# Four graph layers on 64 graphs: the table that sets each engine's order is remade

## The chip, the cores and the metric

The kernel runs on one core of a Trainium2 chip. The metric is device time in microseconds (us) of one execution; lower is better. The core's engines each take their own instructions strictly one after another and are tied only by semaphores: PE (TensorE: matmuls; its weight loads, PEld, overlap them), DVE (VectorE), ACT (ScalarE), POOL (GpSimd) and SP (SyncE, which here only issues DMAs).

## The reference

64 graphs of 128 nodes with 128 features each pass four layers, with a residual and a layer norm after each. All graphs are independent of each other.

```python
x = _layernorm(x + _L0_gnn_ref(x, adj, ...))   # graph attention, masked softmax, elu
x = _layernorm(x + _L1_gnn_ref(x, adj, ...))   # q/k/v attention, then two swish + layernorm + linear steps
x = _layernorm(x + _L2_gnn_ref(x, mask, adj, ...))  # gated relational convolution
x = _layernorm(x + _L3_gnn_ref(x, adj, ...))   # graph attention with 4 heads
```

In layer 2 only relation 1 occurs in these inputs; a flag found at run time from the largest entry of `adj` decides whether a block for other relations is run, and it is skipped.

## The kernel before

**Groups.** Four graphs make a group, 16 groups in all, numbered k = 0 to 15. One group is a chain of some 75 dependent steps that passes from engine to engine: matmuls and transposes on PE, copies out of PSUM, exponentials and tanh on ACT, maxima, norm statistics and gates on DVE, residual sums and the root of each norm on POOL. The last layer treats the four graphs of a group one after another in two pairs ("heads", steps `h_z` to `h_out`): the graphs 0 and 2 in the group's own PSUM bank, 1 and 3 in a shared odd bank.

**What limits overlap.** There are CHAINS = 6 sets of work tiles and own PSUM banks; group k uses set c = k mod 6, so `own_bank3` serves groups 3, 9 and 15, and group k can begin (step `l0_valp`, L1129) only when group k - 6 has given its last heads result (`h_out`). Input tiles come in LOADS = 4 sets (k mod 4), the odd banks and the e_ tiles in SHARED = 2 (k mod 2).

**What sets the order.** Every engine's program is written as generators, one per group (and one per graph for the heads), that yield a step's name ahead of its instructions. `interleave` always advances the generator with the smallest due time, and the due times are the tables `AT` (for each step 16 numbers, one per group) and `AT_FIRST` (the preparation and the scan for the flag). The numbers are used for nothing else: they are a ranking, and no engine waits for one. An instruction that must wait holds up everything behind it on its engine.

**Names.** PE: L1129 is a group's first step (`l0_valp`); L1136, L1138, L1140 are `l0_z`; L1069 is a transpose of any layer; L1080 with L1077 is a projection with bias; L1223, L1224 are `h_z`, L1229 the heads' transposes and L1236 their last matmuls (`h_pv`); L1033 to L1051 are the preparation of the weights. DVE: L673, L679, L680 make the masks from `adj`, L539 to L566 are the preparation. POOL: L826 makes a further mask, L812 is the root in each norm. SP: L480, L485, L489 load a group's xT, adj and x, L493 stores the result, L500 loads `adj` again for the scan. On PE each f32 matmul shows as two MATMUL records in the trace, a transpose or a bf16 matmul as one; so a group's L1129 is four matmuls in the order and x8 in the trace.

Of the kernel before, what the change touches and what calls it, by code (L numbers as in the profile page):

```python
# [1278 lines left out]
```

## Time and profile before

| | |
|---|---|
| runs, median (lowest to highest) | 522.71 us (522.22 to 526.16), 3 runs |
| the profiled execution | 523.12 us, its span 521.3 us |
| granted TensorE clock, mean | 0.941 of full speed |
| PE busy | 456.0 us, 87%, 3255 matmul records |
| PEld busy | 389.6 us, 75% |
| DVE busy | 409.6 us, 79% |
| ACT busy | 370.5 us, 71% |
| POOL busy | 334.8 us, 64% |

The span runs from the first to the last instruction; 1.8 us of the execution lie around it. No engine is busy all the time, and PE comes nearest. The chain that ended last is put down to PE for 38% of the span, DVE 26%, ACT 16%, POOL 12%, so it passes through all engines.

### The profile page before, as it was taken

How to read it: one execution, taken by the hardware profiler on the slowest of the kernel's cores; microseconds unless marked ns; L12 is line 12 of the kernel's file. 1: busy time of each engine (PE TensorE's matmuls, PEld its weight loads, DVE VectorE, ACT ScalarE, POOL GpSimd, SP SyncE). 2: the span in 40 equal slices, each digit the busy share in tenths (PEclk: the TensorE clock that was granted, in tenths of full speed). 3: DMA queues.
4: the chain of work that ended last, by engine and by line, in shares of the span. 5: the costliest groups of instructions: out<-in, count | busy, mean ns of one | idle time of the engine just before them, and what ended most of it. 6: DMA issues, size and time to landing. Idle time of an engine off the chain costs nothing.

```text
span 521.3 us, 9536 instructions
## 1 busy us (share of the span) xinstructions
PE 456.0 (87%) x3255; PEld 389.6 (75%) x3255; DVE 409.6 (79%) x980; ACT 370.5 (71%) x1070; POOL 334.8 (64%) x427
## 2 busy tenths in 40 slices
...
GB/s 324 166 176 208 122 43 1 23 2 2 62 22 62 21 62 63 22 81 2 41 41 1 43 2 2 22 1 22 23 0 21 3 22 1 2 22 1 21 21 20
DMA packets 12446, 23.41 MB, mean 45 GB/s; under 512 B 1504, under 2 KB 1760, under 8 KB 12384
## 3 DMA queue, kind: packets, MB, share of 16 engines
...
HBM read 18.43 MB, written 4.19 MB: 43 GB/s over the span
## 4 chain that ended last, share of the span: by engine, by line
PE 38%; DVE 26%; ACT 16%; POOL 12%; issue 4%; DMA 3%; SPq 1%; DVEq 0%; ACTq 0%; POOLq 0%
PE own_bank L1080 6%; POOL rstd L812 6%; DVE stats L624 4%; PE odd_bank L1236 4%; PE own_bank L1069 4%; PE own_bank L1236 4%; ACT pr L1009 3%; ACT qT L1009 3%; PE odd_bank L1229 2%; PE own_bank L1191 2%; DVE res L754 2%; DVE h_nmax L766 2%; ACT pr L912 2%; PE own_bank L1087 2%; DMA adj<-adj_in 2%
## 5 line engine op out<-in xcount | busy, mean ns | idle before, releaser
L812 POOL TENSOR_TENSOR rstd<-veps,half_pow 128x4 f32<-128x4 f32 x112 | 119.8, 1070 | 6.4
L808 POOL TENSOR_SCALAR veps<-stats 128x4 f32<-128x4 f32 x80 | 20.2, 253 | 77.1 <-DVE stats L624 76.9
L906 ACT ACTIVATE xT<-own_bank 128x512 f32<-128x512 f32 x80 | 47.4, 605 | 20.5 <-PE own_bank L1069 20.5
L826 POOL TENSOR_SCALAR one_m<-adj 128x512 bf16<-128x512 int32 x16 | 33.7, 2104 | 30.1 <-PE odd_bank L1224 15.7
L1009 ACT ACTIVATE pr<-sc,h_nmax 128x128 f32<-128x128 f32 x128 | 40.9, 397 | 8.3 <-DVE h_nmax L766 7.7
L624 DVE BATCH_NORM_STATS2 stats<-t 128x6 f32<-128x256 f32 x96 | 36.0, 417 | 8.8 <-POOL t L851 8.8
L1009 ACT ACTIVATE qT<-val,h_nmax 128x128 f32<-128x128 f32 x128 | 40.6, 392 | 0.0
L851 POOL TENSOR_TENSOR t<-t,res 128x512 f32<-128x512 f32 x16 | 20.7, 1293 | 28.6 <-DVE t L772 28.5
L1236 PE MATMUL odd_bank<-h,xT 128*128 128x33 f32 x256 | 37.0, 293 | 0.4 <-ACT xT L1013 0.4
L1087 PE MATMUL own_bank<-val,pT 128*128 128x128 f32 x256 | 35.3, 283 | 1.9 <-ACT pT L906 1.9
L1236 PEld LDWEIGHTS odd_bank<-h,xT 128*128 128x128 f32 x256 | 36.0, 216 | 0.9 <-ACT xT L1013 0.5
L624 DVE BATCH_NORM_STATS2 stats<-sc 128x6 f32<-128x256 f32 x96 | 35.6, 415 | 1.5 <-POOL sc L796 1.2
L1080 PEld LDWEIGHTS own_bank<-w,xT 128*128 128x128 f32 x256 | 35.1, 199 | 2.1 <-issue 0.3
L1236 PE MATMUL own_bank<-h,pT 128*128 128x33 f32 x256 | 34.9, 283 | 0.2 <-ACT pT L1013 0.2
L1087 PEld LDWEIGHTS own_bank<-val,pT 128*128 128x128 f32 x256 | 32.2, 196 | 3.8 <-ACT pT L906 2.6
L1080 PE MATMUL own_bank<-w,xT 128*128 128x128 f32 x256 | 35.0, 281 | 0.0
L1236 PEld LDWEIGHTS own_bank<-h,pT 128*128 128x128 f32 x256 | 33.7, 205 | 1.4 <-ACT pT L1013 0.5
L1229 PE MATMUL own_bank<-cst,pr 128*128 128x128 f32 x128 | 22.1, 300 | 11.2 <-ACT pr L1009 10.9
L1005 ACT ACTIVATE sc<-own_bank 128x512 f32<-128x512 f32 x32 | 19.2, 601 | 16.5 <-PE own_bank L1224 16.5
L1077 PE MATMUL own_bank<-bias_parts,ones_h 128*128 128x512 bf16 x64 | 25.6, 400 | 4.2 <-ACT xT L906 2.2
L906 ACT ACTIVATE val<-own_bank 128x512 f32<-128x512 f32 x32 | 19.4, 610 | 13.1 <-PE own_bank L1129 8.3
L906 ACT ACTIVATE t<-own_bank 128x512 f32<-128x512 f32 x32 | 19.1, 601 | 13.1 <-PE own_bank L1080 12.8
...
## 6 DMA issues: line engine op xcount, KB each, us to landing
...
```

The lines of the kernel that those rows point to most:

```text
L624: last = v.bn_stats(stats[u.c][:, half, :, :].rearrange("p a s -> p (a s)"), src[:, HALF * half:HALF * half + HALF, :].rearrange("p g k -> ...
L812: g_.tensor_tensor(rstd[c][:], veps[c][:], half_pow[:], ALU.pow).then_inc(S[norm + "_rstd"], 1)
L826: g_.tensor_scalar(one_m1[c][:], adj[l][:], 1.0, -1.0, ALU.is_equal, ALU.add).then_inc(S["one_mask"], 1)
L851: g_.tensor_tensor(t1[c][:], t1[c][:], res[c][:], ALU.add).then_inc(S["l3_res"], 1)
L906: nc.scalar.activation(dst, src, func, **kw).then_inc(S[name], 1)
L1009: last = nc.scalar.activation(h_pr[c][d][:, h, :], h_sc[c][d][:, h, :], ACT.Exp, bias=h_nmax[c][:, d, h:h + 1])
L1069: last = t.transpose(cut(u.own, g), src[u.c][:, g, :], ident)
L1077: t.matmul(quarters(bank), ones_h[:], bias_parts[:, bias, :].unsqueeze(1).broadcast_to(wide), start=True, stop=False, skip_group_check=True)
L1080: last = t.matmul(cut(bank, g), xT[u.c][:, g, :], weights, start=bias is None and g == 0, stop=g == PER_GROUP - 1, skip_group_check=True)
L1087: last = t.matmul(cut(u.own, g), pT[u.c][:, g, :], val[u.c][:, g, :], start=True, stop=True)
L1229: last = t.transpose(cut(z, h), h_pr[c][d][:, h, :], ident)
L1236: last = t.matmul(z[:, h * HS:(h + 1) * HS], h_pT[c][d][:, h, :], h3[c][:, g, h, :], start=True, stop=True)
```

## The change

Only the numbers in `AT` and `AT_FIRST` are replaced, in all their rows. Every instruction, wait, tile and operand is the same; what changes is the order in which each engine takes them. Two lines of the diff:

```diff
-    "l0_z": (14.17, 16.19, 19.46, 24.96, 28.7, 34.31, 126.72, 150.7, 177.56, 187.36, 212.93, 246.32, 271.44, 326.83, 338.98, 356.27),
+    "l0_z": (8.45, 16.76, 19.18, 27.54, 39.23, 49.43, 132.37, 151.44, 163.86, 214.23, 219.08, 233.2, 279.42, 297.2, 326.99, 368.7),
```

PE at the start of the program, in its order of before. `own_bank0` is group 0, `own_bank1` group 1, `own_bank2` group 2; the odd banks hold the preparation's products here.

```order
L1021 MATMUL odd_bank0<-first 128x256
L1129 MATMUL own_bank0<-first,x0T0 128x128 x4
L1129 MATMUL own_bank1<-first,x0T1 128x128 x4
L1033 MATMUL odd_bank0<-cst,work 128x128 x4
L1035 MATMUL odd_bank1<-work,cst 128x128
L1035 MATMUL odd_bank1<-w1a,cst 128x128
L1035 MATMUL odd_bank1<-work,cst 128x128 x2
L1129 MATMUL own_bank2<-first,x0T2 128x128 x4
```

And the same place of PE in the order of the change.

```order
L1021 MATMUL odd_bank0<-first 128x256
L1129 MATMUL own_bank0<-first,x0T0 128x128 x4
L1136 MATMUL own_bank0<-x0T0,w12 128x512
L1138 MATMUL own_bank0<-w12,x0T0 128x128 x4
L1140 MATMUL own_bank0<-pos_m10,big_gat 128x512
L1033 MATMUL odd_bank0<-cst,work 128x128 x4
L1035 MATMUL odd_bank1<-work,cst 128x128
L1035 MATMUL odd_bank1<-w1a,cst 128x128
L1035 MATMUL odd_bank1<-work,cst 128x128 x2
L1129 MATMUL own_bank1<-first,x0T1 128x128 x4
L1129 MATMUL own_bank2<-first,x0T2 128x128 x4
```

Group 0's second step (L1136 to L1140) moved ahead of the preparation, and group 1's first step moved behind it. On DVE the three mask operations of group 0 (L673, L679, L680) moved with it, from behind the preparation's L539 to L566 to ahead of them. On SP the load of x0T0 for group 4, which waits for group 0's `l0_z`, moved from behind group 3's loads of adj and x to ahead of them.

PE where group 15, the last, begins, in the order of before (banks 0 to 5 hold groups 12, 13, 14, 15, 10, 11).

```order
L1087 MATMUL own_bank1<-val1,pT1 128x128 x4
L1205 MATMUL own_bank4<-e_part0,diag2 128x128
L1077 MATMUL odd_bank0<-bias_parts,ones_h 128x512
L1080 MATMUL odd_bank0<-w3,xT4 128x128 x4
L1069 MATMUL own_bank0<-cst,sc0 128x128 x4
L1129 MATMUL own_bank3<-first,x0T3 128x128 x4
L1077 MATMUL own_bank0<-bias_parts,ones_h 128x512
L1080 MATMUL own_bank0<-w1,xT0 128x128 x4
```

And where it begins in the order of the change.

```order
L1236 MATMUL odd_bank1<-h33,xT3 128x33 x4
L1205 MATMUL own_bank5<-e_part1,diag1 128x128
L1205 MATMUL own_bank4<-e_part0,diag2 128x128
L1077 MATMUL odd_bank0<-bias_parts,ones_h 128x512
L1080 MATMUL odd_bank0<-w3,xT4 128x128 x4
L1129 MATMUL own_bank3<-first,x0T3 128x128 x4
L1205 MATMUL own_bank5<-e_part1,diag2 128x128
L1077 MATMUL odd_bank1<-bias_parts,ones_h 128x512
L1080 MATMUL odd_bank1<-w3,xT5 128x128 x4
```

Group 15's first step now follows the last step of group 9 (`own_bank3`, h33, the first row here) by four rows, and group 10 (`own_bank4`) and group 11 (`own_bank5`) stand at the same step of layer 3 at that point, where in the order of before group 11 is behind it. Counted in matmul records of PE over the whole order (two per f32 matmul, one per transpose or bf16 matmul, the skipped block left out: 3255 in all, as in the trace), the places of the groups' first and last matmuls are these:

| group | first, before | first, change | still to come after its last, before | after its last, change |
|---|---|---|---|---|
| 0 | 2 | 2 | 2545 | 2478 |
| 3 | 99 | 107 | 2071 | 1978 |
| 6 | 751 | 797 | 1486 | 1361 |
| 9 | 1192 | 1396 | 872 | 687 |
| 10 | 1398 | 1413 | 675 | 478 |
| 11 | 1602 | 1562 | 496 | 319 |
| 12 | 1806 | 1911 | 318 | 228 |
| 13 | 2113 | 2055 | 131 | 123 |
| 14 | 2303 | 2261 | 56 | 52 |
| 15 | 2406 | 2579 | 0 | 0 |

Between the last matmul of a group and the first of the next group in the same bank stand, added up over the ten hand-overs, 442 records before and 301 in the change; the hand-over from group 3 to group 9 alone is 8 before and 119 in the change.

## Rows read from the trace of the kernel before

**Rows 1.** The page: busy time, share of the span and instructions of an engine.

```profile
PE 456.0 (87%) x3255; PEld 389.6 (75%) x3255; DVE 409.6 (79%) x980; ACT 370.5 (71%) x1070; POOL 334.8 (64%) x427
```

**Rows 2.** Busy time by stretch: length, engines with instruction counts, granted clock, DMA share, GB/s.

```profile
131.54:368.90 237.36, 225.02 (x1657) 196.10 (x1656) 196.19 (x464) 186.04 (x541) 170.95 (x213) 0.95 0.10 32
368.98:392.60 23.62, 22.86 (x176) 19.46 (x175) 21.28 (x48) 20.76 (x62) 16.68 (x24) 1.00 0.03 12
392.60:417.20 24.60, 23.39 (x181) 20.12 (x180) 20.53 (x48) 22.34 (x69) 16.36 (x23) 1.00 0.04 13
417.20:447.60 30.40, 27.03 (x179) 23.69 (x179) 22.80 (x58) 19.28 (x52) 20.07 (x28) 0.83 0.03 10
447.60:478.40 30.80, 25.06 (x187) 20.98 (x188) 23.04 (x52) 19.36 (x49) 14.32 (x20) 1.00 0.03 11
478.40:513.30 34.90, 23.87 (x133) 18.59 (x132) 17.08 (x43) 17.41 (x44) 9.25 (x13) 0.76 0.04 16
```

**Rows 3.** Timeline of PE: start, length, operation; hand-over to group 6, groups 14 and 15.

```profile
129.67 1.06 PE L1236 MATMUL odd_bank<-h,xT 128*128 128x33 f32 x8
...
131.54 1.06 PE L1129 MATMUL own_bank<-first,x0T 128*128 128x128 f32 x8
...
355.58 1.06 PE L1129 MATMUL own_bank<-first,x0T 128*128 128x128 f32 x8
...
368.98 1.06 PE L1129 MATMUL own_bank<-first,x0T 128*128 128x128 f32 x8
...
491.05 1.06 PE L1236 MATMUL odd_bank<-h,xT 128*128 128x33 f32 x8
...
511.31 1.90 PE L1236 MATMUL odd_bank<-h,xT 128*128 128x33 f32 x8
```

**Rows 4.** Timeline of SP's queue: the last store.

```profile
518.68 0.33 SPq L493 DMA_DIRECT2D out<-res  x1
```

**Rows 5.** Busy time by stretch around two falls of the granted clock; columns as above.

```profile
217.00:227.00 10.00, 7.17 (x51) 5.45 (x49) 8.26 (x18) 6.26 (x18) 8.17 (x12) 1.00 0.33 105
227.00:241.00 14.00, 13.07 (x59) 12.17 (x60) 7.78 (x20) 7.44 (x22) 7.83 (x10) 0.51 0.08 21
241.00:251.00 10.00, 10.00 (x77) 8.55 (x76) 6.27 (x16) 8.44 (x22) 7.41 (x8) 1.00 0.01 2
...
432.00:442.00 10.00, 9.23 (x38) 7.79 (x39) 6.46 (x18) 4.27 (x9) 6.18 (x10) 0.50 0.00 0
```

**Rows 6.** Timeline of PE at the start; in brackets the idle time before and its end.

```profile
6.49 2.08 PE L1129 MATMUL own_bank<-first,x0T 128*128 128x128 f32 x8 [1.27 <-DMA x0T<-xT_in]
11.22 2.08 PE L1129 MATMUL own_bank<-first,x0T 128*128 128x128 f32 x8 [2.66 <-DMA x0T<-xT_in]
13.10 1.91 PE L1033 MATMUL odd_bank<-cst,work 128*128 128x128 f32 x8
...
18.50 1.10 PE L1136 MATMUL own_bank<-x0T,w 128*128 128x512 f32 x2
...
20.55 1.02 PE L1136 MATMUL own_bank<-x0T,w 128*128 128x512 f32 x2
```

**Rows 7.** Timeline of DVE at the start.

```profile
10.11 0.28 DVE L539 TENSOR_SCALAR w1a<-work,cols 128x128 f32<-128x128 f32 x1 [5.72 <-DMA bias_f<-biases_in]
...
15.96 0.40 DVE L673 TENSOR_SCALAR pos_m<-adj 128x512 bf16<-128x512 int32 x1
...
23.25 0.42 DVE L673 TENSOR_SCALAR pos_m<-adj 128x512 bf16<-128x512 int32 x1
```

**Rows 8.** Timeline of POOL at the start.

```profile
7.42 1.95 POOL L826 TENSOR_SCALAR one_m<-adj 128x512 bf16<-128x512 int32 x1 [6.35 <-DMA adj<-adj_in]
```

**Rows 9.** Timeline of SP's queue: group 3's adj load, and group 4's xT load.

```profile
7.22 0.43 SPq L485 DMA_DIRECT2D adj<-adj_in  x1
...
20.74 0.33 SPq L480 DMA_DIRECT2D x0T<-xT_in  x1
```

More of the change, by code:

```diff
@@ L137 @@
-    "masks": (13.54, 14.53, 17.6, 19.79, 45.47, 49.79, 91.76, 108.15, 120.49, 146.77, 178.9, 203.47, 239.7, 269.07, 297.41, 308.43),
[4 rows of a table removed]
-    "na_stats": (32.57, 34.06, 44.02, 60.09, 70.4, 89.83, 155.77, 178.15, 220.03, 224.05, 242.08, 276.73, 290.41, 356.65, 368.9, 386.23),
-    "na_x": (35.41, 37.59, 47.5, 62.98, 75.75, 107.83, 157.99, 180.89, 222.45, 226.87, 245.57, 279.92, 292.63, 358.88, 371.34, 388.45),
[4 rows of a table removed]
-    "nb_stats": (52.93, 54.97, 69.65, 82.28, 107.07, 150.4, 190.85, 215.66, 250.5, 257.58, 280.25, 313.25, 341.83, 382.26, 397.68, 412.77),
@@ L161 @@
-    "l3_rhs": (100.84, 108.87, 138.21, 162.12, 182.52, 213.1, 242.85, 281, 304.87, 321.84, 350.28, 375.55, 401.97, 434.43, 441.99, 464.61),
-    "l3_lhs": (101.58, 109.28, 138.63, 162.54, 183.65, 213.52, 243.27, 281.42, 306.14, 322.85, 350.69, 376.2, 402.63, 435.07, 442.6, 465.03),
[4 rows of a table added]
+    ),
+    "pos_mask": (8.01, 14.69, 16.93, 17.94, 35.65, 38.86, 39.23, 39.59, 61.67, 67.77, 141.92, 160.89, 171.23, 222.37, 229.23, 246.56),
+    "masks": (8.34, 16.26, 17.27, 21.27, 49.73, 54.87, 97.46, 112.29, 115.78, 147.07, 180.39, 192.6, 245.51, 255.55, 274.28, 321.35),
[4 rows of a table added]
@@ new lines @@
+    "na_stats": (32.65, 38.11, 42.97, 49.07, 64.23, 76.9, 157.79, 169.82, 187.61, 235.57, 244.85, 254.7, 299.41, 313.7, 342.23, 384.48),
+    "na_x": (35.24, 41.17, 45.07, 51.79, 67.44, 83.3, 160.04, 171.89, 189.68, 238.85, 249.38, 258.98, 301.94, 318, 346.03, 386.69),
[4 rows of a table added]
+    "nb_stats": (56.77, 66.12, 71.57, 86.05, 86.71, 106.75, 191.45, 202.05, 224.86, 265.47, 277.15, 286.78, 323.74, 338.58, 364.79, 404.93),
+    "nb_x": (59.23, 68.74, 73.66, 91.54, 95.42, 111.6, 193.55, 204.63, 227.96, 271.29, 280.33, 288.89, 327.5, 340.94, 369.53, 407.33),
@@ new lines @@
+    "n1_gated": (65.52, 74.86, 80.46, 100.78, 102.41, 130.21, 204.03, 210.84, 233.56, 288.29, 294.07, 298.09, 335.86, 349.21, 375.72, 412.82),
+    "nc_stats": (66.78, 75.57, 81.17, 101.75, 106.09, 131.39, 205.08, 211.55, 234.91, 289.81, 294.78, 300.67, 336.57, 350.48, 376.43, 413.53),
+    "nc_x": (70.02, 78.16, 84.26, 104.36, 111.96, 134.46, 208.77, 214.87, 239.18, 291.88, 298.69, 306.36, 339.24, 353.67, 378.59, 416.12),
+    "nd_stats": (76.24, 82.64, 93.42, 110.94, 121.48, 141.17, 213.35, 220.45, 244.17, 302.55, 303.21, 314.37, 351.47, 357.71, 386.03, 423.21),
@@ new lines @@
+    "nd_x": (79.43, 87.38, 96.43, 113.8, 124.14, 143.58, 216.41, 222.73, 247.24, 306.69, 307.73, 319.54, 355.48, 360.71, 389.05, 426.28),
+    "ne_stats": (81.98, 90.28, 99.34, 122.14, 129.55, 146.41, 221.11, 226.7, 254.04, 309.14, 310.77, 325.15, 359.75, 364.13, 392.48, 428.72),
+    "ne_x": (85.22, 93.08, 101.42, 129.22, 132.68, 148.63, 223.79, 229.97, 256.24, 312.12, 317.43, 331.58, 361.98, 366.2, 394.55, 431.28),
+    "l2_v": (92.34, 100.04, 110.19, 142.84, 156.36, 170.48, 234.16, 239.82, 271.62, 318.8, 342.89, 346.37, 377.84, 393.23, 402.37, 438.89),
@@ new lines @@
+    "l2_res": (94.7, 103.64, 112.99, 144.74, 158.46, 174.64, 236.27, 242.09, 273.56, 320.63, 346.99, 348.49, 379.67, 399.07, 406.61, 440.72),
+    "nf_stats": (95.75, 105.43, 115.03, 145.66, 159.38, 175.47, 237.59, 243.5, 275.07, 322.15, 347.83, 349.81, 380.5, 399.97, 412.16, 441.55),
+    "nf_x": (98.16, 109.86, 117.66, 149.98, 161.78, 177.54, 240.57, 246.23, 278.48, 324.6, 351.14, 352.13, 383.03, 402.04, 414.29, 443.62),
+    "l3_rhs": (104.75, 119.63, 127.55, 167.78, 179.43, 200.64, 250.61, 253.08, 297.41, 340.26, 366.53, 370.3, 396.56, 418.39, 430.61, 450.24),
@@ L163 @@
+    "l3_lhs": (105.09, 121.14, 128.88, 169.48, 179.85, 200.98, 251.19, 253.7, 297.75, 340.6, 368.61, 370.64, 396.89, 418.93, 430.95, 450.57),
     "h_leaky": (
[4 rows of a table removed]
[4 rows of a table added]
     ),
     "h_max": (
[4 rows of a table removed]
[4 rows of a table added]
     ),
     "h_rs": (
[4 rows of a table removed]
[4 rows of a table added]
     ),
     "h_out": (
[4 rows of a table removed]
-    ),
-    "ng_stats": (123.92, 137.45, 161.37, 185.91, 206.68, 237.75, 266.96, 302.75, 331.62, 349.52, 374.37, 400.15, 427.1, 455.68, 468.76, 484.57),
-    "ng_x": (127.83, 140.2, 163.61, 189.05, 209.17, 240.42, 269.78, 305.29, 333.92, 351.75, 378.66, 403.38, 430.84, 458.98, 470.99, 486.8),
@@ L213 @@
-    "ng_centred": (127.76, 139.61, 163.52, 188.64, 208.84, 239.91, 269.12, 304.91, 333.78, 351.68, 378, 403.23, 430.43, 458.48, 470.92, 486.73),
-    "ng_y": (128.55, 140.34, 164.25, 189.37, 209.64, 241.87, 269.91, 305.63, 334.51, 353.63, 379.29, 403.96, 431.16, 459.2, 471.64, 487.45),
-    "load_xT": (0.87, 5.24, 7.86, 10.49, 16.39, 18.35, 21.63, 27.98, 30.87, 36.65, 128.88, 152.87, 179.73, 189.53, 215.1, 248.49),
-    "load_adj": (1.75, 6.12, 8.74, 11.36, 17.26, 19.23, 22.5, 28.86, 46.35, 50.55, 130.68, 153.74, 180.6, 191.32, 215.97, 249.36),
@@ L217 @@
-    "load_x": (2.62, 6.99, 9.61, 12.23, 32.61, 34.9, 42.63, 58.57, 69.37, 88.79, 155, 176.55, 212.77, 223.58, 241.95, 276.73),
-    "store": (129.76, 141.11, 165.02, 190.4, 210.41, 242.82, 270.69, 306.41, 335.28, 354.4, 380.07, 404.73, 431.93, 459.98, 472.42, 488.23),
[4 rows of a table added]
+    ),
+    "ng_stats": (128.22, 147.88, 163.33, 195.07, 210.18, 228.48, 277.82, 293.41, 326.1, 367.94, 395.89, 417.64, 429.95, 445.86, 457.92, 472.07),
+    "ng_x": (130.81, 150.89, 166.53, 197.14, 212.25, 231.75, 281.34, 295.48, 329.28, 371.02, 397.97, 419.72, 432.99, 448.25, 459.99, 474.14),
@@ new lines @@
+    "one_mask": (5, 11.29, 13.39, 17.58, 19.7, 22.91, 118.24, 135.41, 152.59, 182.36, 197.66, 218.79, 266.43, 283.05, 314.6, 356.21),
+    "l0_res": (30.27, 35.3, 40.77, 47.7, 61.38, 74.97, 155.27, 167.27, 184.3, 233.67, 243.52, 250.84, 297.8, 312.34, 340.62, 383.15),
+    "na_veps": (33.39, 38.85, 43.74, 49.81, 64.97, 79.37, 158.54, 170.56, 188.35, 236.92, 247.76, 256.05, 300.15, 316.55, 342.97, 385.22),
+    "na_rstd": (33.65, 39.11, 44, 50.07, 65.23, 79.63, 158.8, 170.82, 188.61, 237.69, 248.02, 256.82, 300.41, 316.93, 343.23, 385.48),
@@ new lines @@
+    "na_y": (34.72, 40.18, 45.07, 51.14, 66.3, 82.1, 159.87, 171.89, 189.68, 238.89, 250.26, 257.89, 301.61, 318.95, 344.3, 386.55),
+    "xb_ready": (36.56, 42.48, 45.72, 52.23, 69.96, 87.72, 162.98, 172.54, 190.33, 240.48, 252.09, 259.42, 303.2, 320.11, 346.48, 388.4),
+    "nb_veps": (57.51, 66.88, 72.31, 87.29, 87.5, 108.21, 192.19, 202.79, 225.6, 266.21, 278.28, 287.52, 326.03, 339.32, 366.14, 405.67),
+    "nb_rstd": (57.8, 67.17, 72.59, 90.21, 93, 109.43, 192.48, 203.08, 225.88, 268.37, 279.26, 287.81, 326.43, 339.61, 367.59, 405.96),
@@ new lines @@
+    "nb_y": (58.87, 68.37, 73.66, 91.41, 94.78, 111.02, 194.72, 204.15, 228.32, 269.44, 281.86, 288.88, 327.63, 341.87, 369.37, 407.03),
+    "nc_veps": (68.18, 76.32, 81.91, 102.49, 107.44, 132.62, 205.82, 212.77, 235.65, 290.55, 296, 301.42, 337.32, 351.83, 377.17, 414.28),
+    "nc_rstd": (68.95, 76.58, 82.91, 102.75, 108.42, 133.39, 206.08, 213.56, 235.91, 290.81, 296.79, 302.19, 337.58, 352.6, 377.43, 415.05),
+    "nc_y": (71.21, 77.78, 86.71, 103.82, 110.44, 134.46, 207.15, 214.76, 237.11, 293.05, 299.06, 304.46, 338.65, 353.8, 378.5, 417.29),
@@ new lines @@
+    "nd_veps": (77.59, 84.93, 94.59, 111.68, 122.22, 141.91, 214.57, 221.19, 244.97, 305.04, 305.23, 316.74, 353.61, 359.38, 387.13, 423.95),
+    "nd_rstd": (78.36, 85.7, 95.36, 111.94, 122.48, 142.17, 215.34, 221.45, 246.17, 305.42, 306.43, 317.94, 354.38, 359.64, 387.39, 424.21),
+    "l1_res": (80.64, 88.98, 97.76, 114.94, 125.4, 144.72, 217.56, 224.37, 249.03, 307.84, 309.07, 321.36, 358.15, 361.92, 390.19, 427.42),
+    "ne_veps": (82.72, 91.22, 100.09, 123.49, 130.81, 147.18, 222.46, 228.13, 254.78, 310.3, 311.57, 326.24, 360.65, 364.87, 393.22, 429.88),
@@ new lines @@
+    "ne_rstd": (83.92, 91.99, 100.35, 123.75, 131.61, 147.56, 222.72, 228.9, 255.04, 310.56, 313.59, 329.8, 360.91, 365.13, 393.48, 430.14),
+    "ne_y": (85.12, 94.01, 101.42, 124.82, 132.81, 154.54, 223.79, 230.1, 256.24, 311.76, 319.53, 331.42, 363.15, 368.6, 395.82, 431.34),
+    "nf_veps": (96.49, 106.17, 116.17, 147.37, 160.45, 176.21, 238.7, 244.78, 275.81, 322.89, 348.57, 350.56, 381.24, 400.71, 412.9, 442.29),
+    "nf_rstd": (96.75, 106.43, 116.43, 148.81, 160.71, 176.47, 239.47, 245.16, 277.27, 323.15, 348.83, 350.82, 381.5, 400.97, 413.16, 442.55),
@@ new lines @@
+    "nf_y": (98.99, 107.63, 117.5, 151.41, 164.43, 177.54, 241.74, 247.18, 278.49, 324.22, 349.9, 352.02, 382.57, 402.04, 414.47, 443.62),
+    "l3_res": (126.63, 145.95, 161.75, 193.49, 208.88, 226.89, 276.04, 291.82, 324.8, 366.36, 394.59, 416.06, 428.65, 444.45, 456.62, 470.77),
+    "ng_veps": (128.96, 148.62, 164.24, 195.81, 210.92, 229.91, 279.07, 294.15, 327.44, 369.18, 396.64, 418.38, 431.15, 446.61, 458.66, 472.81),
+    "ng_rstd": (129.22, 149.82, 165.01, 196.07, 211.18, 230.68, 280.27, 294.41, 328.21, 369.95, 396.9, 418.64, 431.92, 446.87, 458.92, 473.07),
@@ new lines @@
+    "ng_centred": (130.23, 150.83, 166.02, 197.08, 212.19, 231.69, 281.28, 295.42, 329.22, 370.96, 397.91, 419.65, 432.93, 447.88, 459.93, 474.08),
+    "ng_y": (131, 151.99, 166.67, 199.61, 212.96, 232.34, 282.44, 296.19, 330.81, 371.61, 398.56, 420.3, 433.58, 448.53, 460.58, 474.73),
+    "load_xT": (1.05, 6.29, 7.34, 12.58, 13.63, 18.94, 21.35, 31.16, 44.43, 53.25, 134.54, 153.74, 166.03, 216.4, 221.25, 236.05),
+    "load_adj": (2.1, 8.39, 10.49, 14.68, 16.78, 19.99, 22.4, 35.36, 52.18, 56.39, 135.59, 154.79, 167.08, 217.45, 222.3, 237.09),
@@ L219 @@
+    "load_x": (3.15, 9.44, 11.53, 15.73, 32.21, 36.63, 42.33, 49.03, 62.7, 76.3, 156.6, 169.23, 185.63, 235, 244.85, 252.16),
+    "store": (131.68, 152.66, 168.15, 200.28, 213.63, 233.01, 283.12, 296.86, 331.49, 372.28, 399.23, 420.98, 434.25, 449.2, 461.25, 475.41),
 }
 AT_FIRST = {
-    "prep_fold": 9.46, "prep_multiply": 13.3, "prep_finish": 18.15, "scan_turn": 56.29, "flag_t": 58.1,
-    "prep_folded": 11.53, "prep_products": 14.37, "prep_last": 20.47, "prep_rel": 20.76, "flag_a": 57.63,
-    "prep_operands": 7.55, "prep_selectors": 9.36, "prep_slots": 15.95, "prep_biases": 21.04,
@@ L224 @@
-    "scan": (25.54, 26.13, 29.24, 30.54, 33.33, 34.82, 37, 38.76, 41.06, 42.83, 44.78, 46.9, 48.42, 50.5, 52.33, 54.38),
-    "scan_all": 55.73, "scan_top": 56.8, "flag_v": 57.29,
-    "scan_load": (3.5, 4.37, 26.23, 27.11, 29.94, 31.74, 34.03, 35.77, 37.69, 39.46, 41.76, 43.53, 45.48, 47.6, 49.12, 51.48),
+    "prep_fold": 12.21, "prep_multiply": 15.87, "prep_finish": 21.15, "scan_turn": 60.79, "flag_t": 61.77,
+    "prep_folded": 14.25, "prep_products": 18.22, "prep_last": 22.24, "prep_rel": 22.69, "flag_a": 62.12,
```

43 lines of the change are left out of this document (5 added, 38 removed), and 184 rows, old and new, of the table AT.

## The prediction

> **What bounds the kernel now.** I read the page's busy times first: PE leads with 456.0 us of 521.3 [rows 1], so some 65 us of its time are idle. Then the busy times by stretch, with the cuts put at the places where a group ends in the order of before. From 131.54 us (group 6's first matmul, right behind group 0's last) to 368.90 us (group 15's first) PE is busy 225.02 of 237.36 us: 95% [rows 2, 3]. Six groups are in flight there, one per PSUM bank, and PE is close to the bound. 1657 matmul records in 237.36 us are 6.98 per us. Behind 368.98 us no group begins any more, and each cut is the end of a group: the pace is 176 / 23.62 = 7.45 per us with six groups in flight, 181 / 24.60 = 7.36 with five, 179 / 30.40 = 5.89 with four, 187 / 30.80 = 6.07 with three, and 133 / 34.90 = 3.8 with two and one [rows 2]. The idle time of PE in those five pieces is 0.76, 1.21, 3.37, 5.74 and 11.03 us. So the end of the kernel is bound by how long one group's chain of dependent steps takes, the middle by PE, and the price of a matmul record rises as groups run out: that is what the reader is to see. PE's last record ends at 513.2 us; the store is issued at 518.68 us and the span ends at 521.3 [rows 3, 4], so 8.1 us lie behind PE's last matmul, and 1.8 us around the span.
>
> **Middle: is there room in it at all?** The row says 95% busy. In the stretch 241 to 251 us PE is busy 10.00 of 10.00 us and its weight loads 8.55 us [rows 5], so with PE saturated the loads are busy 85%; the middle's loads are busy 196.10 / 237.36 = 83% [rows 2], which is 97% of that. By both rows a better order can win at most about 12 us there (237.36 - 225.02). The Trainium skill ("Trainium Kernel Development and Optimization", Performance Expectations) calls matmul busy time a bad metric for the distance to the roofline and the busy share of LDWEIGHTS a good one; taken as it stands, 83% would leave 41 us of room in the middle, against the 12 us of the row. The saturated stretch speaks against that reading here, and the sum goes by the row.
>
> **The change, part by part.** No instruction is added or removed, so PE's 3255 records stay and only their packing can change. Three places matter.
>
> *The tail.* Group 15 begins at record 2579 instead of 2406: 676 records are left instead of 849. Before, 675 were left at 392.6 us (group 10's end), and from there PE needed 513.3 - 392.6 = 120.7 us. In the new order more groups are still alive over those records. Group 10 ends with 478 left, 11 with 319, 12 with 228, 13 with 123, 14 with 52. Each piece at the pace that the same number of groups in flight had before [rows 2]: 198 records at 7.4 (six) are 26.8 us; 159 at 7.36 (five) 21.6 us; 91 at 5.89 (four) 15.4 us; 105 at 6.07 (three) 17.3 us; the last 123 at 3.8 are 32.4 us. Sum 113.5 us: 7.2 us less than 120.7. The four-group pace of before held 10 us at the half level of the clock, in which 38 records ran [rows 5]; the other 20.4 us ran 141, 6.9 per us. At that pace the 91 records take 13.2 us, 2.2 less. I take 1 us of these 2.2, since nothing says whether the clock falls there again. Tail: **-8.2 us**. Bounds: if five groups go no faster than four did with the clock down (5.89), the 159 take 27 us and the gain is 1.8 us; if four, five and six all run at 7.4 at the full clock, it is about 10.
>
> *The hand-overs in the middle.* A bank stands unused between one group's last and the next group's first matmul. Over the ten hand-overs that is 301 records instead of 442, 141 fewer. One bank of six empty costs at most a sixth of the pace: 141 / 6 / 6.98 = 3.4 us. PE hides much of it (95% busy), and the hand-over 3 to 9 gets worse (119 for 8). The bounds are 0 and 3.4; I take 2, as PE is nearer its bound than the banks are.
>
> *The start.* Before, PE idles 2.66 us waiting for x0T1 behind group 0's first step, and group 0's `l0_z` runs only at 18.50 us, for 2.05 us (to 20.55) [rows 6]. Its mask needs adj0, which has landed at 7.42 us (POOL starts on it then) [rows 8]; DVE idles 5.72 us before 10.11 and makes that mask only at 15.96 [rows 7]. In the new order masks and `l0_z` fall into these idle times, so the 2.05 us of matmuls are hidden up to about 11.4 us and the preparation (13.10 before) is not delayed. SP must now wait for `l0_z` of group 0 before it issues group 3's adj, at about 11.4 instead of 7.22 us [rows 9]; that load's mask ran at 23.25 us before [rows 7], far behind, so this costs nothing. Were the cover gone, every load behind would be late by some 4 us. At group 0's end PE has 67 records more behind it (777 for 710). If group 0 still ends near 131 us, these are 67 / 6.98 = 9.6 us won; if group 0 ends later by just that, nothing. Group 0 waits for PE at few places, but other groups' steps now stand before its own. Between the ends I take 2 us, the part that the 2.66 us of PE's filled idle time alone bears out.
>
> Sum: 8.2 + 2 + 2 = 12.2 us. From the profiled execution's 523.1 us that gives 510.9, rounded to **511.0 us**. The median of the runs shown, 522.71, lies 0.4 us under the profiled execution; I do not correct for it.
>
> **The rivals.** *Group 15 can't be that fast: no change.* By the sum, group 15 begins at 392.6 - 4 = 388.6 us and PE ends 112.5 us later. Before, it took 144.2 us from 368.98 to 513.2, group 14 136.5 us (355.58 to 492.1) and group 0, first in every queue, 124.2 us (6.49 to 130.7) [rows 3, 6]. A group's steps depend on each other, so a chain may have a floor. For it: no group of these did 112. Against it: group 0's 124 us hold some 9 us before its late `l0_z` (18.50 against the 9 us at which its first step was out), which leaves 115, and group 15 has fewer groups beside it the longer it runs. With a floor at 124 us PE ends at 512.6 and the time is 512.6 + 8.1 + 1.8 = 522.5 us: same.
>
> *The late bank: slower.* Bank 3 serves groups 3, 9 and 15, and group 9 now starts 204 records later. If group 15 needs the 136.5 us of group 14 in spite of the emptier engines, PE ends at 388.6 + 136.5 = 525.1 and the time is 535.0 us. From about 129 us on it decides for slower by 1%. Against it: group 14 shared its first 60 us with five or six groups and had 952 records beside it, group 15 has 676.
>
> *The clock: faster still.* At 227 to 241 us the granted clock is 0.51, that is 1.2 in place of 2.4 GHz nearly throughout, and PE does 59 records in 14 us, against 77 in 10 us behind it: 108 would have fitted, so about 6.4 us are lost. Ahead of the fall PE was busy 7.17 of 10 us [rows 5]. The middle's mean clock of 0.95 over 237 us means about 24 us at the half level [rows 2], some 11 us lost in all. An order with fewer idle places may lose half of it: 511 - 5.5 = 505.5 us. The Trainium skill ("TensorE: Matmul & The Clock Gate", Part 1) says that the throttled state is the default and that activity releases it; the trace agrees as far as PE was idle 28% before the fall. The other sign exists as well: one such stretch more costs 5 to 6 us.
>
> *The order doesn't do what it says.* Engines take their queues in order, so a misplaced row stalls all behind it. The scan's loads stand behind a load of x that waits for group 0's first residual; were DVE to stall on them the start's 2 us are lost and perhaps 3 more: about 516 us. This lies inside the first forecast's own range.
>
> **How the numbers follow.** Forecast as summed, 505 to 517: chance 0.58. Clock or start better still, 498 to 505: 0.17. Floor or late bank eats it, 517.5 to 528: 0.18. Slower: 0.07. A change of about 1% (5.2 us) is what a measurement of this kernel can tell from none. Faster by over 1%: 0.75; same 0.18; slower 0.07. The range 501 to 522 leaves out half of the second case (0.08) and about 0.10 of the last two.
>
> **What would show it.** Right: group 15's L1129 near 389 us and PE's last L1236 ended near 501; PE busy over 90% until about 50 us before the end; the pieces with five and four groups in flight at 7 records per us or more; `l0_z` of group 0 before 12 us; PE's first L1129 into bank 0 for group 6 at 131 to 137 us. Wrong: group 15 needs 124 us or more from first to last matmul; group 0's end at 140 us or later; more than 60 us at the half clock ahead of the last group's heads; DVE stalls on scan loads of over 3 us in all.

## The result, and the profile after

| | before | change |
|---|---|---|
| median (lowest to highest) | 522.47 us (516.91 to 526.16), 4 runs | 501.89 us (501.56 to 503.65), 4 runs |
| ratio | | 0.9647, 95% interval 0.9568 to 0.9726 |
| the profiled execution, its span | 523.12, 521.3 us | 501.87, 500.1 us |
| mean granted clock | 0.941 | 0.950 |

The kernel became 3.5% faster, 20.6 us by the medians, where 11.5 us were forecast; 501.89 lies at the lower edge of the range of 501 to 522. To read the later numbers one has to know that the kernel before varies more from run to run than the changed one: its 53 runs measured beside the experiments and in the repeat lie between 514.3 and 526.3 us, the shorter ones with the higher granted clock, while the six runs of the changed kernel lie between 501.3 and 503.7.

The page's busy times after, which answer to [rows 1]:

```profile
PE 443.5 (89%) x3220; PEld 384.8 (77%) x3255; DVE 406.3 (81%) x980; ACT 369.2 (74%) x1070; POOL 335.1 (67%) x427
```

The work is the same; 35 MATMUL records are missing from this trace, the 3255 weight loads are all there. So from here on records are counted by weight loads. PE's busy time fell by 12.5 us; the missing records and the clock both lie in that.

Now the stretches that answer to [rows 2], cut where the same groups begin and end in the new order (columns as there; PE ends at 492.0 us):

```profile
131.18:380.09 248.91, 234.28 (x1766) 205.42 (x1783) 209.57 (x504) 199.97 (x587) 185.98 (x235) 0.99 0.10 30
380.09:408.70 28.61, 25.94 (x198) 22.09 (x198) 24.38 (x52) 22.48 (x60) 18.51 (x23) 1.00 0.03 11
408.70:429.50 20.80, 19.52 (x157) 17.46 (x158) 18.54 (x43) 16.50 (x49) 11.57 (x17) 1.00 0.05 15
429.50:443.00 13.50, 11.91 (x94) 10.14 (x95) 12.36 (x30) 11.21 (x31) 7.70 (x12) 0.99 0.05 20
443.00:461.00 18.00, 16.51 (x106) 14.16 (x106) 13.09 (x31) 13.50 (x36) 8.74 (x12) 0.82 0.05 16
461.00:492.00 31.00, 23.33 (x124) 18.57 (x125) 15.57 (x39) 15.88 (x41) 7.60 (x11) 0.70 0.05 18
```

Group 15 begins at 380.09 us and PE ends 111.9 us later. The pieces with six, five, four, three and fewer groups in flight took 28.6, 20.8, 13.5, 18.0 and 31.0 us; the sum of the prediction had 26.8, 21.6, 15.4, 17.3 and 32.4. The middle's clock is 0.99 where it was 0.95.

Cutting both traces at the same records of PE shows where the time went. Before:

```profile
0.00:131.30 131.30, 108.44 (x749) 90.30 (x750) 105.80 (x266) 85.24 (x258) 83.14 (x105) 0.99 0.32 106
131.30:166.90 35.60, 34.01 (x252) 29.29 (x250) 31.22 (x73) 28.59 (x82) 27.38 (x36) 0.95 0.17 53
...
166.90:349.40 182.50, 171.93 (x1252) 149.50 (x1251) 148.61 (x352) 142.82 (x418) 129.45 (x160) 0.94 0.09 29
349.40:381.40 32.00, 31.50 (x252) 27.99 (x251) 27.24 (x62) 26.27 (x78) 22.56 (x30) 1.00 0.05 18
...
381.40:513.10 131.70, 109.99 (x759) 92.47 (x758) 94.12 (x224) 87.58 (x238) 68.57 (x94) 0.90 0.03 11
```

And the change:

```profile
0.00:125.10 125.10, 106.01 (x740) 91.66 (x750) 104.93 (x265) 84.79 (x258) 86.10 (x111) 0.96 0.35 111
125.10:158.90 33.80, 32.19 (x249) 28.37 (x250) 29.48 (x78) 27.15 (x75) 25.90 (x32) 1.00 0.10 33
...
158.90:333.40 174.50, 165.61 (x1240) 144.66 (x1251) 147.48 (x350) 145.40 (x432) 129.87 (x162) 0.98 0.11 35
333.40:369.40 36.00, 32.88 (x250) 28.74 (x252) 28.08 (x66) 22.70 (x63) 26.32 (x37) 1.00 0.03 9
...
369.40:491.90 122.50, 106.71 (x750) 91.37 (x757) 93.74 (x219) 89.15 (x245) 63.27 (x82) 0.90 0.04 14
```

| records of PE | before | change | difference |
|---|---|---|---|
| start to 751 | 131.3 | 125.1 | 6.2 |
| 751 to 1000 | 35.6 | 33.8 | 1.8 |
| 1000 to 2250 | 182.5 | 174.5 | 8.0 |
| 2250 to 2500 | 32.0 | 36.0 | -4.0 |
| 2500 to PE's end | 131.7 | 122.5 | 9.2 |

The sum is 21.2 us, the difference of the two spans. The start gave 6.2 us, the tail 9.2, and 5.8 came from between, where the prediction had taken 2 for the start, 8.2 for the tail and 2 for the middle. The experiments ask what each part is made of.

### The profile page after: what moved, and what is told of

The parts are those of the page before. It is cut to its first block, busy times and chain, and to the rows that moved or that the text cites. A ratio compares the mean times of both kernels' runs of the same rounds, so it can differ in the third digit from the quotient of the medians.

```text
span 500.1 us, 9501 instructions
## 1 busy us (share of the span) xinstructions
PE 443.5 (89%) x3220; PEld 384.8 (77%) x3255; DVE 406.3 (81%) x980; ACT 369.2 (74%) x1070; POOL 335.1 (67%) x427
## 4 chain that ended last, share of the span: by engine, by line
PE 27%; DVE 25%; ACT 19%; POOL 19%; issue 5%; DMA 3%; another core or an unknown queue 1%; DVEq 0%; SPq 0%; ACTq 0%; POOLq 0%
POOL rstd L812 8%; PE own_bank L1080 4%; DVE stats L624 4%; ACT pr L912 4%; DVE h_nmax L766 3%; ACT pr L1009 3%; PE odd_bank L1236 3%; PE own_bank L1236 3%; PE own_bank L1069 3%; ACT qT L1009 3%; POOL sc L796 2%; DVE sc L763 2%; DVE val L763 2%; POOL veps L808 2%; PE odd_bank L1229 2%
## 5 line engine op out<-in xcount | busy, mean ns | idle before, releaser
L808 POOL TENSOR_SCALAR veps<-stats 128x4 f32<-128x4 f32 x80 | 21.2, 269 | 68.8 <-DVE stats L624 68.5
L1236 PE MATMUL own_bank<-h,pT 128*128 128x33 f32 x256 | 34.6, 281 | 3.7 <-ACT pT L1013 3.5
L1236 PEld LDWEIGHTS own_bank<-h,pT 128*128 128x128 f32 x256 | 33.5, 203 | 5.6 <-ACT pT L1013 5.1
L1236 PE MATMUL odd_bank<-h,xT 128*128 128x33 f32 x256 | 36.0, 287 | 0.0
L851 POOL TENSOR_TENSOR t<-t,res 128x512 f32<-128x512 f32 x16 | 20.8, 1302 | 22.6 <-DVE t L772 22.6
L1080 PEld LDWEIGHTS own_bank<-w,xT 128*128 128x128 f32 x256 | 33.7, 192 | 1.3
L1080 PE MATMUL own_bank<-w,xT 128*128 128x128 f32 x256 | 33.7, 275 | 0.0
L1236 PEld LDWEIGHTS odd_bank<-h,xT 128*128 128x128 f32 x256 | 33.6, 204 | 0.1
L912 ACT ACTIVATE pr<-own_bank,nmax 128x128 f32<-128x128 f32 x64 | 23.0, 393 | 6.7 <-DVE nmax L697 6.7
L796 POOL TENSOR_TENSOR sc<-sc,x 128x512 f32<-128x512 f32 x16 | 20.9, 1304 | 10.5 <-DVE sc L691 10.5
L912 ACT ACTIVATE pr<-sc,nmax 128x128 f32<-128x128 f32 x64 | 24.9, 399 | 3.3 <-DVE nmax L687 3.2
L1069 PE MATMUL own_bank<-cst,pr 128*128 128x128 f32 x128 | 21.2, 291 | 6.1 <-ACT pr L912 5.6
```

The costliest lines, as they stand in the source:

```text
L796: g_.tensor_tensor(dst[:], a, b, ALU.add).then_inc(S[name], 1)
L808: ins = g_.tensor_scalar(veps[c][:], m2_of(c), eps, None, ALU.add)
L912: last = nc.scalar.activation(pr[c][:, g, :], src[:, g, :], ACT.Exp, bias=nmax[c][:, g:g + 1], accum_out=rowsum[c][:, g:g + 1])
L1069: last = t.transpose(cut(u.own, g), src[u.c][:, g, :], ident)
L1080: last = t.matmul(cut(bank, g), xT[u.c][:, g, :], weights, start=bias is None and g == 0, stop=g == PER_GROUP - 1, skip_group_check=True)
L1236: last = t.matmul(z[:, h * HS:(h + 1) * HS], h_pT[c][d][:, h, :], h3[c][:, g, h, :], start=True, stop=True)
```

## The experiments

### Four spliced orders: do the parts add up?

Both tables stand in the kernel; every step whose due time in the first lies under a cut keeps it, and all others follow in the order of the second. `look_up` reads a step's due time from the tables that it is given. The instructions are the same.

```diff
 def due_time(k, name):
+    due = look_up(AT, AT_FIRST, k, name)
+    return due if due < CUT else 1000 + look_up(AT_THEN, AT_FIRST_THEN, k, name)
```

The new order up to group 6's first step, then the old (CUT = 127).

> The new order up to group 6's first step (about 131 us), the old order for all steps that are left. The traces of the two kernels put 46 more matmul records ahead of that point in the new order at the same time, 6.9 us at the middle's pace. Theory 'the start is worth 6.9 us and stays': 522.5 - 6.9 = 515.6 us. Rival 'the start's lead is lost again, since the chain of the last group decides': 521 to 523 us. Third: the whole gain comes from the start: 502 us.

Measured: 522.98 us (519.36 to 527.71, 10 runs), ratio 1.0063 (1.0013 to 1.0112) to the kernel before.

The old order up to there, then the new (CUT = 124).

> The old order up to group 6's first step, the new order for all that is left. If the parts add up, middle and tail alone give the rest of the 20.6 us: 522.5 - 13.7 = 508.8 us. If the start decides: 519 to 523 us. If the rest alone decides: 502 us.

Measured: 524.15 us (522.92 to 528.01, 10 runs), ratio 1.0132 (1.0086 to 1.0177).

By the totals no part is worth anything, and both expectations of an additive gain missed. The first total lies in the range of the rival whose start's lead is lost again (521 to 523 us), but not for that rival's reason: the lead was gone right behind the cut, not in the chain of the last group. The stretches show it. The splice with the new start, with the pieces of records up to 1000 and from 2500:

```profile
124.30:169.10 44.80, 37.36 (x252) 30.28 (x251) 28.22 (x72) 30.48 (x83) 22.98 (x28) 0.92 0.13 42
...
376.60:509.40 132.80, 111.73 (x758) 93.83 (x757) 93.99 (x224) 87.46 (x238) 68.75 (x94) 0.87 0.03 11
```

The splice with the new rest:

```profile
132.40:184.30 51.90, 37.63 (x252) 31.64 (x251) 32.07 (x80) 26.71 (x74) 30.46 (x39) 0.84 0.07 22
...
395.00:517.40 122.40, 107.55 (x758) 91.35 (x757) 93.87 (x219) 89.11 (x245) 63.01 (x82) 0.90 0.04 14
```

The new start reaches record 751 at 124.3 us here, as it did in the changed kernel (125.1): its 6 to 7 us are real and repeat. The last 755 records take 132.8 us in the old order and 122.4 in the new, whatever came first: the tail's 9 to 10 us are real too. But the 249 records behind the splice take 44.8 and 51.9 us in place of 33.8 to 35.6. The seam itself costs 9 us in the first splice (against 35.6) and 18 in the second (against 33.8). Part of that is the clock, 0.92 and 0.84 there. The likely reason for the rest, argued and not shown, is that the second table ranks the groups' steps for a state of progress in which the first has not left them. In the second splice one wait of PE alone is 7.2 us, for a transpose whose input DVE had not made (the line number is that of L1069 behind the second table):

```profile
PE own_bank L1253 <- DVE t L815: 7.2, 1, 7.2
```

The new order up to group 15's first step, then the old (CUT = 366).

> The new order up to group 15's first step, the old order for the last 676 matmul records. Theory 'the tail gains by the state in which group 15 begins (late, with few records left and five other groups alive)': 501 to 504 us, the same as the changed kernel. Rival 'the tail gains by the fine order of its steps': up to 8 us more, 509 us.

Measured: 531.56 us (528.7 to 535.47, 4 runs), ratio 1.0232 (1.0109 to 1.0355).

The old order up to there, then the new (CUT = 348).

> The old order up to group 15's first step (849 records left), the new order for the rest. Theory 'state': no gain, 520 to 523 us. Rival 'fine order of the tail': 514 us.

Measured: 539.2 us median (532.83 to 548.21, 4 runs).

All figures expected of these two missed, by 16 us and more at the medians. In the first of them group 15 begins at 378.2 us, with the same 676 records left as in the changed kernel, and PE needs 143 us for them instead of 112:

```profile
378.20:521.50 143.30, 109.15 (x679) 88.72 (x678) 83.08 (x192) 82.28 (x213) 52.50 (x72) 0.83 0.03 12
```

So the state in which group 15 begins does not carry the tail's gain by itself; the order of its steps must fit that state. The lower clock (0.83, against 0.89 over the changed kernel's tail) is part of this loss too. How much of the loss is the seam's and how much would be the old order's in any case, a splice can't tell.

The second one has a use of its own. Up to record 2406 its order is that of the kernel before, and its records 1000 to 2250 ran so:

```profile
167.80:341.80 174.00, 163.05 (x1252) 141.07 (x1251) 148.65 (x352) 141.80 (x418) 129.53 (x160) 1.00 0.10 30
```

174.0 us at a clock of 1.00, against 182.5 us at 0.94 in the kernel before, with the same 1250 records in the same order. (The 3.4 us at the lower level that the next expectation names for this splice lie ahead of record 1000, at 156 us.)

### Both kernels profiled again: is the middle's gain the clock?

> The kernel before, unchanged, profiled once more. Between PE's records 1000 and 2250 its first profile needed 182.5 us with 20.5 us of half-level clock; the same order in the experiment that keeps it up to group 15 needed 174.0 us with 3.4 us. Theory 'the middle's gain was the clock': wherever this run has little half-level clock it needs 174 to 176 us there; with much, up to 183. Rival 'the new order is faster in the middle': 180 us or more whatever the clock.

Measured: 521.58 us (515.75 to 526.15, 8 runs), ratio 1.0019 (0.9945 to 1.0093). The profiled execution took 526.15 us.

> The changed kernel, unchanged, profiled once more. Clock theory: records 1000 to 2250 in 174 to 176 us with little half-level clock, more with much; records 2500 to 3255 in about 122 us (131 in the kernel before), since the tail's gain is the order's.

Measured: 502.17 us (501.29 and 503.04), ratio 0.9695 (0.9571 to 0.9819). The same records in the kernel before, profiled again:

```profile
168.40:351.40 183.00, 172.10 (x1252) 149.15 (x1252) 149.12 (x352) 142.71 (x418) 129.33 (x160) 0.94 0.09 29
```

And the changed kernel again, first its middle from record 751 on, then the pieces behind group 15's start:

```profile
125.30:378.40 253.10, 239.43 (x1832) 207.54 (x1831) 214.57 (x519) 204.59 (x600) 190.97 (x240) 1.00 0.09 30
378.40:407.06 28.66, 26.27 (x201) 22.15 (x199) 24.43 (x52) 22.46 (x60) 18.55 (x24) 1.00 0.03 11
```

The changed kernel's records 1000 to 2250 and 2250 to 2500 in that second profile:

```profile
159.30:331.90 172.60, 164.08 (x1252) 141.40 (x1251) 147.13 (x349) 145.02 (x431) 129.60 (x161) 1.00 0.11 35
331.90:367.90 36.00, 33.23 (x253) 28.79 (x252) 28.12 (x67) 22.79 (x63) 26.21 (x37) 1.00 0.03 9
```

At a clock of 0.94 the old order needs 182.5 and 183.0 us for records 1000 to 2250. At 1.00 it needs 174.0 and the new order 172.6. So the 8.0 us between the first two profiles are almost all the clock's. The next 250 records ran at 1.00 in all these profiles, and there the new order is the slower one, 36.0 us for 32.0 in both profiles of each. Of these 4.0 us, 1.5 are one wait at group 14's first step for the last heads result in its bank, here in the first profile and as long in the second:

```profile
337.20 1.13 PE L1129 MATMUL own_bank<-first,x0T 128*128 128x128 f32 x8 [1.47 <-DVE t L772]
```

The kernel before was at the lower level for 23.9 us between records 751 and 2500, the changed kernel for 6.8. At the price of the same order (8.5 us for 20.5) the difference is about 7 us by this estimate, more than the 5.8 that the two profiles are apart; without the clock the new order loses 1 to 2 us between those records.

Is it the order that keeps the clock up? Between records 1000 and 2250 the old order spent 20.5, 20.5 and 17.1 us at the lower level in the profiles of the kernel before, of its repeat and of the variant with the early step below, but 3.4 us and none in the two splices that keep it there. The new order spent 6.8 us and none in its own two profiles, and at most 6.8 in the seven other runs that keep it there. So the old order meets long falls (one of 10 to 14 us near 230 us, one of 7 to 10 us near 268 us) in three profiles of five and the new order in none of nine, but the old order does not meet them in every execution. The runs without a profile fit: the 12 of the kernel before with a mean clock of 0.953 or more took 514.3 to 516.4 us, the 20 with 0.941 or less 521.6 to 526.3. The changed kernel, at 0.949 to 0.956, is about 13 us faster than the first and about 22 us faster than the second.

### Group 0's early step, taken back and given alone

In the changed kernel: group 0's `l0_z` behind the first products of the preparation, its masks behind DVE's first preparation, group 1's first step ahead again.

```diff
+AT["pos_mask"] = (11.0,) + AT["pos_mask"][1:]
+AT["masks"] = (11.1,) + AT["masks"][1:]
+AT["l0_z"] = (12.5,) + AT["l0_z"][1:]
+AT["l0_valp"] = AT["l0_valp"][:1] + (8.0,) + AT["l0_valp"][2:]
```

> The changed kernel, with only group 0's l0_z put back behind the first products of the preparation, its masks behind the preparation's first vector operations, and group 1's first step back ahead of it. Theory of the prediction (the early l0_z is worth 2 us): 504 us. Rival (the start's 6.2 us arise between 54 and 131 us, in the order of groups 0 to 5; at record 250 the two kernels are only 0.6 us apart): 501.5 to 502.5 us.

Measured: 504.41 us (501.89 to 505.74, 4 runs), ratio to the kernel before 0.9747 (0.9652 to 0.9842). PE again idles 3.23 us for x0T1, and the step comes behind the preparation:

```profile
11.28 2.08 PE L1135 MATMUL own_bank<-first,x0T 128*128 128x128 f32 x8 [3.23 <-DMA x0T<-xT_in]
...
15.81 1.02 PE L1142 MATMUL own_bank<-x0T,w 128*128 128x512 f32 x2
```

Record 751 comes at 128.0 us instead of 125.1, and record 2500 still 2.9 us later than in the changed kernel's second profile, where the clock between them was 1.00 too. The profiled execution, the fastest of the four (501.89), made the time up behind record 2500, in 121.2 us for 123.4 in that profile, at a clock of 0.90 for 0.88.

In the kernel before: the masks, `l0_z` and the copy behind it ahead of the preparation, nothing else.

```diff
+AT["pos_mask"] = (7.4,) + AT["pos_mask"][1:]
+AT["masks"] = (7.5,) + AT["masks"][1:]
+AT["l0_z"] = (8.1,) + AT["l0_z"][1:]
+AT["l0_relu"] = (9.0,) + AT["l0_relu"][1:]
```

> The kernel before, with only group 0's masks and l0_z (and the copy behind it) moved ahead of the preparation. If the early l0_z is worth what putting it late cost in the changed kernel (2.5 us): 519 us at a median of 521.5 for the kernel before. If the order behind it gives the lead away again: 521 to 522 us.

Measured: 517.03 us (512.03 to 523.31, 10 runs), ratio 0.9921 (0.9838 to 1.0003), so unclear; neither expected figure was met. In its profile the lead at record 250 is 1.7 us (52.3 for 54.0 us) and gone at record 500, and record 751 comes at 131.7 us (131.3 before); the clock was 0.97 over this start and 0.99 before. Its fastest runs (512.0 to 513) lie some 2 us under the fastest of the kernel before beside it (514.3). So the step's price is 2.5 to 2.9 us in the changed kernel; given alone to the kernel before it is not shown to stay. The other 3 to 4 us of the start's 6.2 lie in what else differs in the order of groups 0 to 5; no experiment took that apart.

### The hand-over in bank 3

In the changed kernel group 9's first step alone is moved 14 rows of PE ahead, which makes the hand-over from group 3 69 records instead of 119, and all ten together 243 instead of 301 (group 4's last matmuls come 8 records later by it).

```diff
+AT["l0_valp"] = AT["l0_valp"][:9] + (200.4,) + AT["l0_valp"][10:]
+AT["l0_val"] = AT["l0_val"][:9] + (201.5,) + AT["l0_val"][10:]
```

> The changed kernel, with group 9's first step (PE's L1129 and the copy behind it) 14 rows earlier, right behind group 4's last matmuls' forerunners, all its later steps unchanged. Prediction's 'a bank that stands unused costs little, PE is the bound in the middle': 501.5 to 502.5 us. Rival 'the late hand-over in bank 3 costs, since group 15 hangs on it': 499 to 501 us.

Measured: 502.4 us (501.8 to 502.84, 4 runs), ratio to the kernel before 0.9673 (0.9551 to 0.9796). Group 9 begins at 206.4 us instead of 212.5, and the end stays: the shorter hand-over wins nothing that this measurement shows. Only the first step was moved; what moving all of group 9's steps would do is open.

### Group 15's steps ranked later

```diff
+for _name, _due in AT.items():
+    if isinstance(_due[0], tuple):
+        AT[_name] = tuple(d[:15] + (d[15] + 8,) for d in _due)
+    else:
+        AT[_name] = _due[:15] + (_due[15] + 8,)
```

> The changed kernel, with every due time of group 15 raised by 8, so that its steps give way to those of groups 10 to 14. Theory 'group 15's chain decides the end, with no slack': 508 to 511 us. Rival 'the tail is bound by PE's total work, and group 15 has slack': 502 to 504 us.

Measured: 535.69 us (534.64 to 540.04, 4 runs), ratio 1.0336 (1.0235 to 1.0437): both theories fall, the loss is 34 us for a shift of 8. Group 15 begins at 389.5 us, 9.4 later, and then takes 140.5 us instead of 111.9. One part of it shows on PE (lines shifted by 7: L1198 is group 15's `l2_out`, L1236 the heads' transposes, L1076 any transpose, L1206 `l3_ep`):

```profile
491.62 1.16 PE L1198 MATMUL own_bank<-sc,one_m 128*128 128x128 f32 x8 [0.65 <-DVE sc L730]
496.29 1.12 PE L1236 MATMUL own_bank<-cst,pr 128*128 128x128 f32 x4 [3.51 <-ACT pr L1016]
497.54 1.12 PE L1236 MATMUL odd_bank<-cst,qT 128*128 128x128 f32 x4
498.45 1.06 PE L1076 MATMUL own_bank<-cst,res 128*128 128x128 f32 x4
```

Group 15's transposes (L1076) now stand behind group 14's, which wait 3.51 us for their exponentials. PE stands still on a step that isn't ready, with group 15's behind it, and everything behind it in PE's queue is late with it. Waits of that one kind add up between 389.5 and 530 us:

```profile
PE own_bank L1236 <- ACT pr L1016: 16.2, 5, 4.0
```

In the changed kernel this kind of wait (there at L1229) is 4.6 us in five waits from 380 us on, in the kernel before 9.8. So these waits grew by 11.6 us. The clock is the other thing that the profile shows changed, 0.74 from group 15's start to PE's end where the changed kernel has 0.89:

```profile
389.50:530.00 140.50, 110.65 (x635) 94.70 (x633) 74.25 (x177) 77.22 (x205) 46.10 (x63) 0.74 0.03 10
380.09:491.90 111.81, 97.11 (x670) 82.42 (x676) 83.93 (x192) 79.56 (x213) 54.11 (x71) 0.89 0.04 16
```

With fewer records than the changed kernel from there on, PE is busy 13.5 us longer. How much of the clock's fall came from the waits was not separated.

### Filling PE in the last heads

From 477 us on the changed kernel runs its last matmuls at the lower clock (0.52 from 475.8 to 500), the last eight as this row shows:

```profile
490.11 1.90 PE L1236 MATMUL odd_bank<-h,xT 128*128 128x33 f32 x8
```

Six bf16 matmuls into bank 0, free by then, stand behind each of group 15's four `h_z`; their result is not used.

```diff
                          start=False, stop=True).then_inc(S["h_z"], 1)
+                if u.k >= 15:
+                    pe.wait_ge(S["h_out"], PER_GROUP * 13)
+                    for _ in range(6):
+                        t.matmul(own_bank[0][:, :], ones_h[:], flat(graph_sel), start=True, stop=True)
```

> The changed kernel, with six bf16 128x512 matmuls into a bank that is free, behind each of group 15's four h_z, where PE else waits for ScalarE. They compute nothing that is used. From 477 us on the granted clock is at its lower level there. Theory 'it falls since PE idles': it stays at full speed longer, and the last two pairs' matmuls take half as long, 4 to 5 us in all: 497 to 498 us. Rival 'filling only adds matmuls in PE's queue': 502 to 506 us.

Measured: 499.4 us (497.6 to 501.13, 4 runs), ratio to the kernel before 0.963 (0.9502 to 0.9759). The direction is that of the theory, the gain about half of the 4 to 5 us expected. The last three lines of PE's work (L1240 is the L1236 of before):

```profile
485.24 0.66 PE L1233 MATMUL odd_bank<-cst,qT 128*128 128x128 f32 x4 [0.94 <-ACT qT L1009]
485.74 1.07 PE L1240 MATMUL own_bank<-h,pT 128*128 128x33 f32 x8
486.64 1.06 PE L1240 MATMUL odd_bank<-h,xT 128*128 128x33 f32 x8
```

The last eight records took 1.06 us instead of 1.90. Its stretch from 461 us has a clock of 0.88, that of the changed kernel above 0.70:

```profile
461.00:488.00 27.00, 23.13 (x134) 15.84 (x133) 14.71 (x36) 16.00 (x41) 6.67 (x10) 0.88 0.05 20
```

The same with eight such matmuls, behind the `h_z` of groups 14 and 15:

> The same with eight such matmuls, behind the h_z of groups 14 and 15. If the clock stays at full speed from 456 us on: 496 to 498 us; if the filling gets in the way of the other groups' matmuls or of the clock: 503 to 508 us.

Measured: 503.83 us (503.01 to 505.31, 4 runs), ratio to the kernel before 0.9708 (0.958 to 0.9836).

```profile
440.00:462.00 22.00, 21.92 (x143) 18.25 (x142) 14.66 (x39) 14.45 (x39) 9.27 (x13) 0.84 0.04 13
462.00:495.00 33.00, 29.06 (x163) 18.61 (x162) 15.52 (x38) 15.88 (x41) 7.76 (x11) 0.89 0.04 17
```

The clock stays up as well (0.89), and the expectation of 503 to 508 us for filling that gets in the way was met. PE is now busy 21.92 of 22 us while group 15 still has its layers to pass: the filling stands in front of real matmuls. Six behind the last group's steps is the fastest version of this study: 2.5 us under the changed kernel by the medians, and 3.0 under the variant of the hand-over, which ran beside it (502.4 us, 501.8 to 502.84). The size is uncertain all the same: from record 2500 to its end PE took 120.3 us with the filling, and without it 122.5 and 123.4 in the changed kernel's profiles, but 121.2 in the variant with the late step. That the real matmuls run at the higher level behind the filling is shown by their times.

## Why the prediction was right, and where its sizes were off

**The tail, 8.2 us forecast.** Right in mechanism and size. From record 2580 on the two kernels need 120.6 and 111.9 us, 8.7 us apart. Each piece came within 2 us of its term, and some of these errors cancel (six groups took 1.8 us more than their term, four groups 1.9 less). The step that sized it, the pace of the same number of groups in flight, carried. The start of group 15 to PE's end was forecast as 112.5 us and was 111.9. The experiments add a condition that the prediction did not have: this holds for an order that fits. With the same 676 records left and a misfitting order it was 143 us.

**The rival of a floor (124 us), and of the late bank.** Both fell with 111.9 us, and moving group 9's first step back by 50 records had no effect. An end in which the last group needs 140 us does exist, but not through the bank: ranking the last group 8 us later makes it.

**The start, 2 us forecast.** The term was mis-sized: 6.2 us at record 751 (and 7.0 in the splice with the same start), inside the bounds of 0 and 9.6. The part that the prediction worked out, group 0's early `l0_z`, was about right: 2.5 us when taken back, though not shown to stay when given alone to the kernel before. In the trace it began at 9.66 us and ended at 13.4, so it was longer than the 2.05 us counted:

```profile
9.66 2.05 PE L1136 MATMUL own_bank<-x0T,w 128*128 128x512 f32 x2 [0.78 <-ACT val L906]
11.50 1.65 PE L1138 MATMUL own_bank<-w,x0T 128*128 128x128 f32 x8
12.99 0.38 PE L1140 MATMUL own_bank<-pos_m,big_gat 128*128 128x512 bf16 x1
```

No wait stands in front of L1138 or L1140. The matmuls themselves were slow: L1136 took 2.05 us for the two that took 1.10 in the kernel before [rows 6], about the 1.91 us that two of them took at 39.72 us there, where the granted clock was at its lower level. The profile lists 1.00 for the stretch from 9 to 13 us, so the cause stays open. Group 3's adj was issued at 13.77 us, not at 11.4. What the prediction did not weigh was the rest of the order of the first six groups: from 54 to 131 us PE's weight loads are busy 62.6 us instead of 56.3, and of the 6.2 us only 0.6 had come by record 250.

**The hand-overs, 2 us forecast.** The step "a sixth of the pace for an empty bank" fails. At a clock of 1.00 the new order gains 1.4 us from record 1000 to 2250 (172.6 for 174.0) and loses 4.0 from there to 2500, and moving one hand-over changes nothing. In place of a gain of 2 us the middle's order lost 1 to 2. The ceiling of 12 us for the middle rested on one saturated stretch, in which the loads were busy 8.55 of 10 us. The kernel before has another one with 9.13:

```profile
120.00:130.00 10.00, 9.98 (x83) 9.13 (x83) 9.37 (x24) 8.92 (x25) 3.88 (x6) 1.00 0.01 2
```

So the loads' busy share with PE saturated is not one number, and 83% in the middle is no proof that only 12 us could be won; the order tried here won none of it.

**The clock, a rival at -5.5 us.** This happened beside the first case instead of in its place, and it is worth about 7 us of the difference between the two profiles. Its price per us was about right (20.5 us at the lower level cost 8.5 us in the same order; by [rows 5] 14 us cost 6.4). The sum left it out, and no row of before could say that the new order would meet fewer falls. With all parts the difference of the two spans is start 6.2, records 751 to 2500 5.8 (about 7 from the clock, 1 to 2 lost by the order), 2500 to 2580 0.5 and tail 8.7, together 21.2 us.

**The whole.** Faster by over 1%, at 0.75, was the right call, and the size was little more than half: 11.5 us forecast, 20.6 measured. Without the clock's 7 us the two profiles are some 14 us apart, near the 12.2 of the sum. That nearness is partly luck: the start was 4.2 us larger than its term and the middle's order some 3 to 4 us smaller.
